# Epsilon folded into the norms' statistics, normalisation by a diagonal product, and values by rounded high and low parts

## The diff under test

It does two things. In the norms, epsilon isn't added by an instruction of its own: the aggregation reads a third triple that holds the mean 0 and epsilon times the number of elements, so that its variance comes with epsilon in it, and the power takes that. The centred rows are no longer scaled and then transposed; VectorE makes a diagonal matrix of the reciprocal roots, and the product of the centred rows with it transposes and scales at once. In the cross layers' values, ScalarE rounds each half of a piece's weights (128x512) to fp32r as the high part, GpSimd subtracts it from the weights for the low part, GpSimd splits the context in the same way once, and TensorE adds three fp32r products (high by high, low by high, high by low) in place of one float32 product. Some tiles move into the shared work area to make room, and the numbers of filling products change from 8 to 7 and from 3 to 2.

```diff
+        self.cT_parts = sb("ctxT_parts", 2, KC, P, dtype=F32R)
+        self.w_parts = sb("value_weights_parts", 2, 2, 512, dtype=F32R)
+        self.diag = self.small_ctx[:, 0:P]
-        self.l3_q = sb("l3_queriesT", KC, P)
+        self.l3_q = self.work[:, 0:KC * P].rearrange("p (c t) -> p c t", c=KC)
-        self.l3_den = sb("l3_denominators_inverse", 2, P)
+        self.l3_den = self.work[:, 256:512].rearrange("p (m t) -> p m t", m=2)
+        self.folded = self.stats(81).rearrange("p (n k) -> p n k", n=9)
...
+    def set_eps(self, e):
+        e.memset(self.folded[:, :, 6:8], 0.0).then_inc(self.eps_set, 1)
+        e.memset(self.folded[:, 0:6, 8], D * 1e-5).then_inc(self.eps_set, 1)
+        e.memset(self.folded[:, 6, 8:9], D * 1e-6).then_inc(self.eps_set, 1)
+        e.memset(self.folded[:, 7:9, 8], P * 1e-5).then_inc(self.eps_set, 1)
...
# first layer's norm: the same, without the addition of 1e-5
-        e.wait_ge(self.aggr, KC)
-        e.tensor_scalar(self.ve, self.mv[:, :, 1], 1e-5, None, ALU.add).then_inc(self.veps, 1)
...
     def dve_stats(self, e, source, ready):
         self.source = source
         e.wait_ge(*ready)
-        e.bn_stats(self.bn, source).then_inc(self.stats.sem, 1)
+        e.bn_stats(self.bn[:, 0:6], source).then_inc(self.stats.sem, 1)
         e.wait_ge(*self.stats.at(1))
         e.bn_aggr(self.mv, self.bn).then_inc(self.aggr.sem, 1)
         e.wait_ge(*self.aggr.at(1))
-        e.tensor_scalar(self.ve, self.mv[:, 1:2], self.eps, None, ALU.add).then_inc(self.veps.sem, 1)
 
     def pool_rstd(self, e):
-        e.wait_ge(*self.veps.at(1))
-        e.tensor_tensor(self.rs, self.ve, self.g.half[:, :], ALU.pow).then_inc(self.rstd.sem, 1)
+        e.wait_ge(*self.aggr.at(1))
+        e.tensor_tensor(self.rs, self.mv[:, 1:2], self.g.half[:, :], ALU.pow).then_inc(self.rstd.sem, 1)
...
+        e.tensor_scalar(g.diag, g.ident, self.rs, None, ALU.mult).then_inc(self.h.sem, 1)
+
+    def pe(self, e, warm, after=0):
+        g = self.g
+        g.keep_warm(e, "scores1", warm)
+        e.wait_ge(*self.h.at(1))
         for c in range(KC):
-            hn = g.hn[:, c * P:c * P + P]
-            e.tensor_scalar(hn, hn, self.rs, None, ALU.mult).then_inc(self.h.sem, 1)
-
-    def pe(self, e, warm, after=0):
-        g = self.g
-        g.keep_warm(e, "scores1", warm)
-        for c in range(KC):
-            e.wait_ge(*self.h.at(c + 1))
             bank = g.claim(e, f"probsT{c}", self.half[c].at(1))
-            e.transpose(bank[:, 0:P], g.hn[:, c * P:c * P + P], g.ident).then_inc(self.t_full.sem, 1)
+            e.matmul(bank[:, 0:P], g.hn[:, c * P:c * P + P], g.diag, start=True, stop=True)\
+                .then_inc(self.t_full.sem, 1)
...
             if kind:
-                mm = e.matmul(bank[:, :], g.cT[:, half, :], w[:, half, :], start=half == 0, stop=half == 1)
+                e.wait_ge(self.low, 2 * (n // 2) + half + 1)
+                if n == 1 and half == 0:
+                    e.wait_ge(self.ctx_low, 1)
+                high, low = self.weight_parts(n, half)
+                for j, (c, w) in enumerate(((0, high), (1, high), (0, low))):
+                    mm = e.matmul(bank[:, :], g.cT_parts[:, c, half, :], w, start=half == 0 and j == 0,
+                                  stop=half == 1 and j == 2)
+                if half == 0:
+                    mm.then_inc(self.first_half, 1)
...
+    def weight_parts(self, n, half):
+        g = self.g
+        if n % 4 == 3 and n > 3:
+            parts = (g.l0_q_parts, g.l0_k_parts)[half][:, :, :, :].rearrange("p a b n -> p a (b n)")
+            return parts[:, 0, :], parts[:, 1, :]
+        return g.w_parts[:, half, 0, :], g.w_parts[:, half, 1, :]
+
+    def act_high(self, e, n):
+        g = self.g
+        for half in range(2):
+            g.wait_weights(e, self.name(n))
+            if n == 7:
+                e.wait_ge(self.l0.s_full, NPAIR)
+            elif n > 1:
+                before = n - 2 if n < 7 else n - 4
+                e.wait_ge(*((self.full, before + 1) if half else (self.first_half, before // 2 + 1)))
+            e.activation(self.weight_parts(n, half)[0], g.weights(self.name(n))[:, 512 * half:512 * half + 512],
+                         ACT.Copy).then_inc(self.high, 1)
+
+    def low_part(self, e, n):
+        g = self.g
+        for half in range(2):
+            e.wait_ge(self.high, 2 * (n // 2) + half + 1)
+            high, low = self.weight_parts(n, half)
+            e.tensor_tensor(low, g.weights(self.name(n))[:, 512 * half:512 * half + 512], high, ALU.subtract)\
+                .then_inc(self.low, 1)
...
-WARM = [0, 0, 1, 8, 8, 8]
-WARM_FIRST, WARM_CHUNK, WARM_AFTER = 4, 2, 3
+VALUE_PARTS = {5: 1, 7: 3}
+WARM = [0, 0, 1, 7, 7, 7]
+WARM_FIRST, WARM_CHUNK, WARM_AFTER = 4, 2, 2
...
# ScalarE's program: high parts of pieces 1 and 3 in the first layer's steps 5 and 7, then
+            kv.act_high(e, 5)
+            kv.act_high(e, 7)
             kv.act(e, 4)
             l1.act_queries(e)
...
             l1.act_exp(e, 3)
+            kv.act_high(e, 9)
             l1.act_probs(e, 2)
...
             l1.act_exp(e, 7)
+            kv.act_high(e, 11)
             l1.act_probs(e, 6)
...
             kv.act(e, 10)
+            kv.act_high(e, 13)
             l1.act_context(e, 1)
...
                     cross[i].act_step(e, n)
+                    if i == 0 and n == 4:
+                        kv.act_high(e, 15)
...
# GpSimd's program
+                if n == 3:
+                    kv.pool_ctx_parts(e)
                 if n == K1_STEP:
                     l1.pool_keys(e)
+                    kv.low_part(e, 1)
                 if n >= 6:
                     kv.pool_rows(e, n - 6)
+            kv.low_part(e, 3)
             kv.pool_load_rows(e)
+            kv.low_part(e, 5)
             l0.pool_norm(e)
+            kv.low_part(e, 7)
             kv.pool_keys(e, 1)
             kv.pool_rows(e, 2)
             kv.pool_rows(e, 3)
             l1.pool_shift(e, 1)
             l1.pool_shift(e, 3)
+            kv.low_part(e, 9)
             l1.pool_shift(e, 5)
             kv.pool_rows(e, 4)
             l1.pool_shift(e, 7)
+            kv.low_part(e, 11)
             for n in range(5, 8):
                 kv.pool_rows(e, n)
+            kv.low_part(e, 13)
...
                     cross[i].pool_step(e, n)
+                    if i == 0 and n == 4:
+                        kv.low_part(e, 15)
```

More of the change, by code:

```diff
@@ L151, in __init__ @@
         self.st_used = 0
+        self.folded = self.stats(81).rearrange("p (n k) -> p n k", n=9)
+        self.eps_set, self.row_norms = self.sem("eps_triples_set"), 0
     def sem(self, name):
@@ L170, in stats, with fold @@
         return self.st[:, at:at + n]
+    def fold(self, eps):
+        if eps == 1e-6:
+            return self.folded[:, 6, :]
+        self.row_norms += 1
+        return self.folded[:, self.row_norms - 1, :]
+    def set_eps(self, e):
[3 more added lines that the diff above has]
+        e.memset(self.folded[:, 7:9, 8], P * 1e-5).then_inc(self.eps_set, 1)
     def row(self, name):
@@ L278, in __init__ @@
         self.sum, self.sum_t = s("l0_sum_ready"), s("l0_sum_transposed")
-        self.stats, self.aggr, self.veps = s("l0_stats_ready"), s("l0_mean_var_ready"), s("l0_var_eps_ready")
+        self.stats, self.aggr = s("l0_stats_ready"), s("l0_mean_var_ready")
         self.rstd, self.hT = s("l0_rstd_ready"), s("l0_normalised_ready")
@@ L289, in __init__ @@
         self.nm, self.sums, self.rc = st[:, 0], st[:, 1], st[:, 2]
-        self.bn = g.stats(12).rearrange("p (c k) -> p c k", c=KC)
+        self.bn = g.folded[:, 7:9, :]
         self.mv = g.stats(4).rearrange("p (c k) -> p c k", c=KC)
-        self.ve, self.rs = g.stats(KC), g.stats(KC)
+        self.rs = g.stats(KC)
         for i in range(NPAIR):
@@ L551, in dve_norm @@
         for c in range(KC):
-            e.bn_stats(self.bn[:, c, :], bank[:, c * P:c * P + P]).then_inc(self.stats, 1)
+            e.bn_stats(self.bn[:, c, 0:6], bank[:, c * P:c * P + P]).then_inc(self.stats, 1)
         for c in range(KC):
@@ L577, in pool_norm @@
     def pool_norm(self, e):
-        e.wait_ge(self.veps, 1)
-        e.tensor_tensor(self.rs, self.ve, self.g.half[:, :].broadcast_to([P, KC]), ALU.pow).then_inc(self.rstd, 1)
+        e.wait_ge(self.aggr, KC)
+        e.tensor_tensor(self.rs, self.mv[:, :, 1], self.g.half[:, :].broadcast_to([P, KC]), ALU.pow).then_inc(self.rstd, 1)
 class RowStats:
@@ L586, in __init__ @@
         self.g, self.eps = g, eps
-        self.stats, self.aggr, self.veps, self.rstd = g.counts(
-            "norm", stats_ready=1, mean_var_ready=1, var_eps_ready=1, rstd_ready=1)
-        self.bn, self.mv, self.ve, self.rs = g.stats(6), g.stats(2), g.stats(1), g.stats(1)
+        self.stats, self.aggr, self.rstd = g.counts("norm", stats_ready=1, mean_var_ready=1, rstd_ready=1)
+        self.bn, self.mv, self.rs = g.fold(eps), g.stats(2), g.stats(1)
     def dve_stats(self, e, source, ready):
@@ L611, in __init__ @@
```

(19 more changed lines are left out.)

## The computation

```python
def _layernorm(x, scale, offset):        # eps 1e-5; 1e-6 behind layer one
    mu = jnp.mean(x, axis=-1, keepdims=True)
    var = jnp.var(x, axis=-1, keepdims=True)
    return (x - mu) * jax.lax.rsqrt(var + LN_EPS) * scale + offset

x = L0(x, ctx)          # 16 heads of 64, then out projection, sum, norm over the columns
x = L1(x, ctx)          # 32 heads of 8, residual, norm with eps 1e-6
# L2: two cross-attention layers and an MLP, D = 256, 16 heads of 128
for wq, wk, wv, wo in layers:
    h = _layernorm(x, ...)
    q, k, v = h @ wq + bq, ctx @ wk + bk, ctx @ wv + bv      # v: 128 x 2048
    x = x + attention(q, [k, bias_k], [v, bias_v]) @ wo + bo
x = x + gelu(_layernorm(x) @ w_fc1 + b_fc1) @ w_fc2 + b_fc2
# L3: self-attention, cross-attention, MLP, each behind a layernorm
```

## Where the time went without the edit

| | |
|---|---|
| median of 3 runs | 210.46 us (210.35 to 211.75) |
| the profiled execution | 211.82 us, span of its slowest core 209.9 us |
| span of the cores | 207.6 to 209.9 us |
| PE (TensorE matmul) busy | 200.1 us, 95% |
| PEld (weight load) busy | 159.6 us, 76% |
| DVE (VectorE) busy | 112.4 us, 54% |
| ACT (ScalarE) busy | 104.1 us, 50% |
| POOL (GpSimd) busy | 45.3 us, 22% |

### Profiler output for the unedited kernel

How to read it: one execution, slowest core, us unless ns; L and a number is a source line. 1 busy time by engine, 2 the same in 40 slices (tenths; PEclk the granted TensorE clock), 3 DMA queues, 4 the chain that set the end, 5 groups by cost and what they waited for, 6 DMA issues and landing times.

```text
span 209.9 us, 4138 instructions; the slowest of 8 cores (207.6 to 209.9 us)
## 1 busy us (share of the span) xinstructions
PE 200.1 (95%) x1478; PEld 159.6 (76%) x1478; DVE 112.4 (54%) x367; ACT 104.1 (50%) x340; POOL 45.3 (22%) x66
## 2 busy tenths in 40 slices
PE   7999999999999998999999999999999999899894
PEld 7967877688676666677899887998879866666693
DVE  0358777674754578626443345333450479689600
ACT  2146643455621349842585514865628078039350
POOL 3011101426420823832032201231110120110100
PEclk9999888999999999999999999999999999999999
DMA  6999998999995999957800005999910000000000
GB/s 172 249 317 331 334 331 276 327 265 282 348 333 216 260 277 345 310 190 208 240 0 0 3 0 151 318 296 331 333 74 3 2 3 0 0 3 0 3 0 25
DMA packets 10243, 37.55 MB, mean 179 GB/s; under 512 B 1392, under 2 KB 1904, under 8 KB 9584
## 3 DMA queue, kind: packets, MB, share of 16 engines
q1 hardware_dynamic: 9936, 35.20, 53.9%
q0 software_dynamic: 288, 2.10, 2.8%
HBM read 37.16 MB, written 0.13 MB: 178 GB/s over the span
## 4 chain that ended last, share of the span: by engine, by line
PE 63%; DVE 10%; issue 8%; ACT 7%; DMA 5%; POOL 3%; SPq 1%; POOLq 0%; DVEq 0%; ACTq 0%
PE output L1144 6%; DMA rows_and_weight_ring<-in_l_qk 5%; PE project L327 5%; PE project L1100 4%; PE filler L1100 3%; PE output L1288 3%; PE filler L976 3%; PE filler L337 3%; ACT work L461 3%; PE context L378 3%; PE scores L1112 3%; PE scores L350 2%; PE probsT L364 2%; PE context L1131 2%; PE project L1001 2%
## 5 line engine op out<-in xcount | busy, mean ns | idle before, releaser
L461 ACT ACTIVATE work<-scores,stats 128x256 f32<-128x256 f32 x32 | 14.9, 476 | 16.2 <-DVE stats L508 16.2
L1144 PE MATMUL output<-rows_and_weight_ring,l_contextT 128*128 128x256 f32 x64 | 16.6, 385 | 0.5 <-DVE l_contextT L1227 0.3
L538 POOL TENSOR_TENSOR work<-work,stats 128x512 f32<-128x512 f32 x8 | 8.3, 1039 | 39.4 <-DVE stats L525 39.4
L1197 ACT ACTIVATE work<-scores,stats 128x129 f32<-128x129 f32 x32 | 11.5, 364 | 10.4 <-DVE stats L1215 10.4
L976 PEld LDWEIGHTS filler<-ctxT,rows_and_weight_ring 128*128 128x128 f32 x124 | 15.0, 192 | 1.9 <-issue 1.7
L327 PEld LDWEIGHTS project<-rows_and_weight_ring 128*128 128x128 f32 x104 | 13.7, 209 | 2.7 <-issue 1.6
L976 PE MATMUL filler<-ctxT,rows_and_weight_ring 128*128 128x128 f32 x124 | 15.7, 277 | 0.0
L1245 POOL TENSOR_TENSOR work<-work,stats 128x256 f32<-128x256 f32 x14 | 8.6, 611 | 32.7 <-DVE stats L1219 32.7
L327 PE MATMUL project<-rows_and_weight_ring 128*128 128x128 f32 x104 | 14.2, 294 | 0.3 <-DMA rows_and_weight_ring<-in_l_qk 0.3
L602 POOL TENSOR_TENSOR stats<-stats,minus_half 128x1 f32<-128x1 f32 x7 | 3.8, 546 | 47.3 <-DVE stats L598 47.3
L1500 ACT ACTIVATE masked_scores<-masked_scores,stats 128x128 f32<-128x128 f32 x32 | 10.4, 390 | 4.9 <-DVE stats L1557 4.7
(11 more groups left out here) (265 smaller groups left out, 488.3 us busy)
## 6 DMA issues: line engine op xcount, KB each, us to landing
rows_and_weight_ring<-in_l_v SPq DMA_DIRECT2D x12, 512.0 KB, 17.9
rows_and_weight_ring<-in_l_qk SPq DMA_DIRECT2D x8, 512.0 KB, 12.9
rows_and_weight_ring<-in_l_k SPq DMA_DIRECT2D x8, 512.0 KB, 23.3
rows_and_weight_ring<-in_l_q SPq DMA_DIRECT2D x8, 512.0 KB, 8.5
rows_and_weight_ring<-in_l_o SPq DMA_DIRECT2D x8, 512.0 KB, 6.3
rows_and_weight_ring<-in_l_m SPq DMA_DIRECT2D x8, 512.0 KB, 12.2
l_value_rows<-in_l_rows SPq DMA_DIRECT2D x2, 1024.0 KB, 21.7
work<-in_l_rows POOLq DMA_DIRECT2D x2, 1024.0 KB, 13.1
```

The costliest lines, as they stand in the source:

```text
L461: a = e.activation(self.E[:, n % 3, h, i, :], self.S(h)[:, i, :], ACT.Exp, bias=self.nm[:, n % 3, h, i:i + 1], accum_out=self.sums[:, n % ...
L538: e.tensor_tensor(probs, probs, self.rc[:, n % 3, h, :].unsqueeze(2).broadcast_to([P, 2, D]), ALU.mult)\
L1144: mm = e.matmul(g.bank["output"][:, 0:D], self.pair(g.l2_cx[:, n % 2, :])[:, h, :], w[:, 2 * at + h, :], start=False, stop=n == NPAIR - 1 ...
L1197: a = e.activation(g.l2_E[:, n % 3, h, :], g.bank[f"scores{n % 2}"][:, h * (P + 1):(h + 1) * (P + 1)], ACT.Exp, bias=self.nm[:, n % 3, h:h ...
```

## Forecast, written ahead of the run

TensorE was taken to set the pace, with layer one's latencies threaded between value and key pieces. 210.5 - 2.6 (products) + 3.5 (layer one's start) + 1.2 (copies, last pair) - 1.5 (norms) = 211.1 us, range 207.3 to 214.0.

## Timing with the edit

Run time went up by 3.5%.

The changed kernel takes 1.0347 times the time of the kernel before (95% interval 1.0293 to 1.0402), which is 7.3 us on 210.5 us. The forecast was 211.1 us, in a range of 207.3 to 214.0 us.

What follows compares the result with a forecast made beforehand.

Steps and rivals of the forecast that it cites:

- The pair ahead of the first layer's root: GpSimd, behind the value rows' issue: two subtractions (2.48 us) make the root, layer one's queries and maxima wait about 2.4 us.
- The pair ahead of the bias rows: GpSimd, before layer one's first maxima: two more subtractions delay bias rows VectorE awaits; with the root's pair, layer one +3.5 us.
- the gain of the three products: TensorE, cross layers' values: three products take 0.64 against 0.86 us in 16 half pieces; 3.5 us saved, 2.6 on the path.
- The gain of the norms: Seven row norms: each loses a VectorE step, 0.21 us with its handover; 1.5 us off in all.
- Epsilon's step: VectorE, in each of seven row norms: dropping this step of 0.15 us saves 0.21 us with its handover.
- the product with the diagonal: Row norms: the diagonal saves a second scaling but makes the product longer; called about even.
- The later subtractions: GpSimd: the last pair inside the first cross layer, with ScalarE's 16 copies, adds an estimated 1.2 us.
- ScalarE's copies: ScalarE: 16 new copies, at most 0.69 us each, add 1.2 us together with the last pair of subtractions.
- the strongest way to slower: GpSimd, with some 12 us of new work, falls behind through layer one and delays its norm: 214 us; no own chance given.

## Review

### Why the prediction was wrong

The main cause is GpSimd's queue. The change gives GpSimd, which was busy for only 22% of the span, sixteen subtractions of 128x512, some 1.1 us each, and ten of them fall between 68 and 99 us, where layer one needs it. With fourteen of them left out, and all else of the change kept, the kernel took 1.0009 times the time before; with them it took 1.0347 times. The engine that does the shifts and the reciprocal roots does them in program order, so each pair of subtractions ahead of one, which takes 2.1 us, is a wait of up to that for all that hangs on it. With the first two pairs moved to places where GpSimd had time, and the same work in all, the loss fell from 3.5% to 1.0%. The Trainium skill says in "TensorE: Matmul & The Clock Gate", in the table of figures at the top, that GpSimd's instruction queue is strictly first in, first out. The trace agrees: VectorE, whose aggregation is the root's input, had been idle for 3.20 us when the root was there, and the root started at 69.97 us, when the two subtractions ended.

Point by point:

- **The pair ahead of the first layer's root was foreseen, and rightly.** I said that the root would wait about 2.4 us for two subtractions. On a core with full clock it started 1.75 us later (69.97 against 68.22 us): the two took 2.1 us, and GpSimd came to them 0.36 us sooner.
- **The pair ahead of the bias rows was foreseen too.** I put layer one's start at 3.5 us later. Layer one's first maximum started 2.5 us later (75.22 against 72.74 us), and by 82 us, ahead of the later subtractions, layer one was 3.1 us late (the same transposes of its scores started at 82.14 against 79.03 us). With all four of these subtractions kept, and the later ones left out, the cores whose clock held had a median span of 211.1 us, against 207.9 us before: 3.2 us. This term was about right.
- **The step that failed most is the gain of the three products.** I took 2.6 us off for them. The products did get shorter (0.70 us for three against 0.86 us for the float32 one; I had estimated 0.64), so that TensorE saved 16 x 0.16 = 2.6 us of work. That this equals my 2.6 us is chance: I had counted 3.5 us of work and put 2.6 of it on the path. With nothing to make for them, no copies and no subtractions behind the first piece, the kernel took 0.9986 times the time before (0.9953 to 1.002), and the median span of its cores was 207.4 against 207.9 us: 0.5 us of gain at the most likely, and 1.0 at the most. TensorE was busy for 95% of the span and still not the limit where it mattered: most value pieces fill its waits for ScalarE's exponentials and for layer one's norm. Made shorter, they left longer waits: in front of the same transposes of layer one's scores it waited 0.94 in place of 0.75 us.
- **The gain of the norms was mis-sized as well.** I took 1.5 us off. With the norms' part alone the kernel took 0.9992 times the time before. Epsilon's step gives 0.17 us in each norm, and the product with the diagonal, which I had called even, takes 0.71 us for two where two transposes took 0.52.
- **The later subtractions were priced too low.** I gave 1.2 us to them and to ScalarE's copies together, and named a GpSimd that falls behind through the whole layer only as the strongest way to slower, at 214 us. That is what happened. The root of layer one's norm started at 99.58 us, before at 94.03: 5.55 us, of which 3.1 were there ahead of the first of the later subtractions. The difference, 2.4 us, was added behind that. With the first two pairs moved to where GpSimd had time, the kernel took 1.010 times the time before, a median span of 210.5 against 207.9 us, and what is left there is this part.
- **ScalarE's copies cost next to nothing.** I had counted them among the 1.2 us. With them and without the subtractions the kernel took 1.0009 times the time before; the median spans with and without them are 207.8 and 207.4 us.
- **TensorE's clock was not in the forecast.** The waits above leave TensorE busy for 3.97 of 6 us where it had been busy for 5.56. In the profiled execution, three of eight cores then show a granted clock of 0.50 for 3 to 4 us and a fourth, core 1, for some 10 us. Core 1 started the first layer's root 0.16 us ahead of core 3, which kept its clock (69.81 against 69.97 us), and the root of layer one's norm 2.7 us behind it (102.30 against 99.58 us), and by so much it ended later. Over the two executions the eight cores that kept their clock had a median span of 213.4 us, and the eight others 215.5 us. So the rest of the sum is this: 5.6 us of waits on an undisturbed core, and 7.3 us measured for the slowest core, and the 1.7 us between them are a difference that I put down to the clock, in line with these figures. With the subtractions gone or with the first two pairs moved no core showed a fall, and with the early pairs alone seven of eight did in the profiled execution.

The sum that I wrote was 210.5 - 2.6 + 3.5 + 1.2 - 1.5. With the terms as the runs have them it is 210.5 + 0 + 3.1 (start of layer one) + 2.4 (later pairs) + 0 = 216 us, and 217.7 us with the 1.7 us put down to the clock. What two shorter products gave ahead of the issue of the value rows, 0.36 us, is in the 3.1 already.

What stays open: why the clock holds on some cores through nearly the same waits. From 66 to 69 and from 69 to 72 us TensorE was busy for 1.59 and 2.38 us on core 3, which kept its clock, and for 1.48 and 2.49 us on core 1, which lost it. The costs of the early and the late subtractions, on the other hand, add up within 0.3 us: by the median spans of cores that kept their clock, 3.2 us for the early ones alone and 2.6 us for what stays when they are moved, against 5.5 us for both together.

### What to carry to other kernels

Work that fills an engine's waits is worth little when made shorter (here some 0.5 of 2.6 us); ask of a piece of work not how busy its engine is but what that engine waits for next, and test it by shortening the piece at no cost. An engine at 22% can still be the wrong place for new work: look at what stands behind it in its program order, put preparations ahead of a wait that the engine has anyway (here it had 7.4 us ahead of the issue of the value rows), and none between a result and those who wait for it. On an engine that keeps its program order, a piece of work whose own input comes late also holds up what stands behind it: here GpSimd was idle for 3.41 us for a rounded copy while a shift stood behind that pair. And count the operation that replaces another: a product that also scales is no longer a transpose, and here it cost what the step it saved had cost.

### What the runs showed of the hardware

- A float32 product of 128x512 took 0.86 us, and three fp32r products of the same size 0.70 us, 0.81 times as long. The Trainium skill says in "FP8 and Floating Point Precision", under "TensorE Precision Notes", that a true float32 product takes four passes through the array. If a rounded product takes one pass, three of them would take 0.75 times as long, an estimate from that page; the trace has 0.81, so the gain was smaller than the count of passes lets one expect.
- Two products of 128x128x128 in float32 took 0.71 us with what lay between, two transposes of the same size 0.52 us.
- GpSimd's subtraction of 128x512 took 1.08 us for the low parts, with an fp32r result, and 1.24 us for the bias rows, with a float32 one; ScalarE's rounding copy took 0.63 us.
- TensorE's clock fell to 0.50, which is 1.2 GHz, on some cores and not on others that had the same waits. On core 1 it fell at 70.7 us, after a wait of 1.52 us that ended at 68.95 us and 1.8 us of products behind it; on core 6 at 71.3 us, and on cores 0 and 4 only at 76.2 and 76.3 us. Stretches of core 1 of the changed kernel (columns: stretch, length, busy us and instructions of PE, PEld, DVE, ACT and POOL, granted clock, DMA share, GB/s):

```profile
66.00:69.00 3.00, 1.48 (x14) 1.27 (x12) 0.77 (x5) 1.84 (x6) 2.62 (x4) 1.00 0.85 221
69.00:72.00 3.00, 2.49 (x9) 1.53 (x10) 0.73 (x2) 0.00 (x0) 3.00 (x4) 0.79 1.03 244
72.00:75.00 3.00, 2.88 (x14) 2.13 (x14) 0.88 (x2) 0.74 (x2) 3.00 (x4) 0.50 1.04 314
...
81.00:84.00 3.00, 3.00 (x22) 1.90 (x20) 0.83 (x2) 1.97 (x7) 0.00 (x0) 1.00 0.98 321
```

In the stretch at 0.50 the group of 16 records of products for the keys took 3.78 us; on core 3 they took 2.05 us.
